# Routed expert slots written out on all engines, their rows gathered whole and turned in quarters

### What is the reference?

```python
def _expert(h, g, u, d):
    return jnp.einsum('...i,hi->...h', silu(h @ g.T) * (h @ u.T), d)
...
def _L0_ffn_ref(x, sg, su, sd, rg, ru, rd, wr, rb):
    H, I, E_ROUTED, TOP_K = (256, 704, 7, 2)
    B, S = (4, 512)
    shared_out = _expert(x, sg, su, sd)
    probs = softmax(x @ wr.T + rb, axis=-1)
    scores, idx = jax.lax.top_k(probs, TOP_K)
    scores = scores / scores.sum(axis=-1, keepdims=True)
    w = jnp.sum(scores[..., None] * one_hot(idx, E_ROUTED), axis=-2)
    out = shared_out
    for e in range(E_ROUTED):
        out = out + w[..., e:e + 1] * _expert(x, rg[e], ru[e], rd[e])
    return out
...
x = x + tanh(g_ffn[0]) * _L0_ffn_ref(_layernorm(x), ...)
```

### Which lines change?

The three loops over two slots become Python loops, so each slot's instructions stand in the program. A slot's rows are gathered by one indirect transfer of whole rows (1 KB) in place of four of pieces; sixteen transposes of 32 x 64 put the blocks where the one of 128 x 256 did. The piece numbers, `pick_lanes`, `piece_rows` and GpSimd's preparation go. Apart from the slots, the sixth turned half of the normed rows goes to bank 7, the logits come one tile of the shared up products later, and some hidden tiles are moved in VectorE's and ScalarE's order. Cut to its core:

```diff
-XN_BANK = [0, 1, 4, 5, 6, 4, 5, 6]
+XN_BANK = [0, 1, 4, 5, 6, 7, 4, 5]
...
-        pick = wp[:, :, :].rearrange("p k (q t) -> p (k q) t", q=2)
         back = bv[:, 2, 0:NSLOT]
-        piece_row = bv[:, 2, NSLOT:NSLOT + 4 * NSLOT].bitcast(U32).rearrange("p (q i) -> p q i", q=4)
-        piece_no = bv[:, 2, C - 1:C]
-        xn_pieces = xn_rows.rearrange("n (j w) -> (n j) w", w=PIECE)
+        row_at = bv[:, 2, NSLOT:2 * NSLOT].bitcast(U32)
...
             turn_xn(3)
+            shared_up(1, 1, 2)
             logits()
-            shared_up(1, 1, 2)
+            shared_up(1, 2, 3)
             turn_logits()
-            shared_up(1, 2, IT)
+            shared_up(1, 3, IT)
...
-            shared_down(2, 0, TT // 2)
-            pick_lanes()
-            shared_down(2, TT // 2, TT)
+            shared_down(2)
             shared_down(3)
...
-            with pe.Fori(1, NSLOT // 2 - 1) as i:
+            for i in range(1, NSLOT // 2 - 1):
                 turn(i * 2 + 1, 1)
                 turn(i * 2 + 2, 0)
...
-            with act.Fori(0, NSLOT // 2 - 1) as i:
+            for i in range(NSLOT // 2 - 1):
                 turn(i * 2 + 1, 1)
                 turn(i * 2 + 2, 0)
...
             def gather(i):
                 if i >= 2:
                     pool.wait_ge(S["xT_ready"], i - 1)
-                for q in range(4):
-                    pool.indirect_dma_start(out=xg[:, i % 2, q * PIECE:(q + 1) * PIECE], out_offset=None, in_=xn_pieces,
-                                            in_offset=bass.IndirectOffsetOnAxis(piece_row[:, q, i:i + 1], 0)
-                                            ).then_inc(gathered[i % 2], 16)
+                pool.indirect_dma_start(out=xg[:, i % 2, :], out_offset=None, in_=xn_rows,
+                                        in_offset=bass.IndirectOffsetOnAxis(row_at[:, i:i + 1], 0)
+                                        ).then_inc(gathered[i % 2], 16)
...
-            shared_hidden(0, 1, 2)
+            shared_hidden(0, 1, 4)
...
-            shared_hidden(0, 2, 5)
+            shared_hidden(0, 4, 5)
...
-                dve.tensor_tensor(back, result_at, back, ALU.add).then_inc(S["routed"], 1)
-
-            def piece_rows():
-
-                dve.wait_ge(S["picked"], 1)
-                dve.tensor_scalar(piece_row.rearrange("p q i -> p (q i)"), ps[:, 6, 0:4 * NSLOT], 4.0, piece_no, ALU.mult, ALU.add
-                                  ).then_inc(S["pieces_ready"], 1)
+                ins = dve.tensor_tensor(back, result_at, back, ALU.add)
+                ins.then_inc(S["routed"], 1)
+                dve.wait_ge(S["routed"], 1)
+                dve.tensor_copy(row_at, back).then_inc(S["rows_ready2"], 1)
...
             def rows_turned(i, b):
 
-                dve.wait_ge(gathered[b], (i - b) * 32 + 64)
-                dve.transpose(xgT[:, b, :, :].rearrange("p h (q r) -> p q h r", q=4),
-                              xg[:, b, :].rearrange("p (q h c) -> p q h c", q=4, h=2)).then_inc(S["xT_ready"], 1)
+                dve.wait_ge(gathered[b], (i - b) * 8 + 16)
+                for j in range(4):
+                    for r in range(4):
+                        ins = dve.transpose(xgT[j * QUARTER:(j + 1) * QUARTER, b, :, r * QUARTER:(r + 1) * QUARTER],
+                                            xg[r * QUARTER:(r + 1) * QUARTER, b, j * PIECE:(j + 1) * PIECE].rearrange(
+                                                "r (h c) -> r h c", h=2))
+                ins.then_inc(S["xT_ready"], 1)
...
-            with dve.Fori(1, NSLOT // 2 - 1) as i:
+            for i in range(1, NSLOT // 2 - 1):
                 turn(i * 2 + 1, 1, False)
                 turn(i * 2 + 2, 0, False)
```

More of the change, by code:

```diff
@@ L358, in program @@
                  "shared_load routed_load route_load up_mm silu_done h_done rest_zeros down_mm acc_done gathered0 gathered1 xT_ready "
-                 "copied up2_mm silu2_done h2_done down2_mm y_ready scattered based routed pick_ready picked pieces_ready").split()
+                 "copied up2_mm silu2_done h2_done down2_mm y_ready scattered based routed rows_ready2").split()
         S = {n: sem(n) for n in names}
@@ L383, in proj_bank, with xn_bank @@
             return (ps[:, 4, 0:C], ps[:, 5, 0:C], ps7[:, 0:C], ps[:, 2, 0:C], ps[:, 3, 0:C], ps[:, 6, 0:C])[t % NPROJ]
+        def xn_bank(n):
+            return ps7[:, :] if XN_BANK[n] == 7 else ps[:, XN_BANK[n], :]
         def down_bank(tb, t):
@@ L932, in turn_xn @@
                         pe.wait_ge(S["xn_freed"], 1 + XN_BANK.index(XN_BANK[2 * b + k]))
-                    layer_turn(ps[:, XN_BANK[2 * b + k], :], b, k).then_inc(S["xn_turned"], 1)
+                    layer_turn(xn_bank(2 * b + k), b, k).then_inc(S["xn_turned"], 1)
             def shared_up(tb, it0=0, it1=IT):
@@ L951, in shared_down @@
                 if tb == B - 1 and t0 == 0:
-                    pe.wait_ge(S["pieces_ready"], 1)
+                    pe.wait_ge(S["rows_ready2"], 1)
                 elif tb and t0 == 0:
@@ L981, in fill_table @@
                     mm.then_inc(S["table_mm"], 1)
-            def pick_lanes():
-                pe.wait_ge(S["pick_ready"], 5)
-                pe.wait_ge(S["routed"], 1)
-                for q in range(4):
-                    mm = pe.matmul(ps[:, 6, q * NSLOT:(q + 1) * NSLOT], pick[:, q, :], back, start=True, stop=True)
-                mm.then_inc(S["picked"], 1)
             def up_part(b, w, out):
@@ L1214, in xn_out @@
                     act.wait_ge(S["xn_turned"], n + 1)
-                    act.activation(xnT[:, b, n % 2, :], ps[:, XN_BANK[n], :], ACT.Copy).then_inc(S["xn_freed"], 1)
+                    act.activation(xnT[:, b, n % 2, :], xn_bank(n), ACT.Copy).then_inc(S["xn_freed"], 1)
             def shared_silu(tb, it0=0, it1=IT):
@@ L1243, in _ @@
             xn_out(3)
+            shared_silu(1, 1, 2)
             act.wait_ge(S["logits_mm"], 1)
             act.activation(logit_rows, ps7[:, :], ACT.Copy).then_inc(S["logits_out"], 1)
-            shared_silu(1, 1, IT)
+            shared_silu(1, 2, IT)
             act.wait_ge(S["gap_ready"], 1)
@@ L1444, in _ @@
             pool.memset(hT[1][REST:P, WHOLE, :], 0.0).then_inc(S["rest_zeros"], 1)
-            pool.wait_ge(S["logits_turned"], 1)
             pool.wait_ge(S["rest_zeros"], 3)
[L1449 to L1454, removed]
             def gather(i):
@@ L1475, in _ @@
             pool.wait_ge(S["rows_out"], 32)
-            pool.wait_ge(S["pieces_ready"], 1)
+            pool.wait_ge(S["rows_ready2"], 1)
             gather(0)
@@ L1714, in _ @@
             scaled(3)
-            shared_hidden(1, 0, 1)
+            shared_hidden(1, 0, 2)
             link(dve.memset(lg[:, :, NE:E8], -3e38))
@@ L1734, in _ @@
             first_largest(lg, m1, s1)
-            shared_hidden(1, 1, 2)
+            shared_hidden(1, 2, 3)
             link(dve.scalar_tensor_tensor(out=lg[:, :, :], in0=s1[:, :, :], scalar=-3e38, in1=lg[:, :, :],
@@ L1874, in turn @@
                 result(i - 1, 1 - b, first)
-            shared_hidden(1, 2, IT)
+            shared_hidden(1, 3, IT)
             token_weights()
@@ L1889, in _ @@
             finish_table()
-            piece_rows()
             shared_out(2)
```

### Where does the old version spend its time?

How to read it: one execution, slowest core, us unless ns; L and a number is a source line. 1 busy time by engine, 2 the same in 40 slices (tenths; PEclk the granted TensorE clock), 3 DMA queues, 4 the chain that set the end, 5 groups by cost and what they waited for, 6 DMA issues and landing times.

```text
span 1325.2 us, 23729 instructions
## 1 busy us (share of the span) xinstructions
PE 1272.7 (96%) x7876; PEld 695.7 (52%) x7877; DVE 895.3 (68%) x1787; ACT 844.7 (64%) x1243; POOL 497.5 (38%) x747
## 2 busy tenths in 40 slices
PE   9999999999999999999999999989998998999997
PEld 5654333333333333333333333545688888888886
DVE  6788899999999999999999997545322222222221
ACT  4655788888888888888888888522114444444442
POOL 5666122242332422422323224210035666666662
PEclk9999999999999999999999999999999999999999
DMA  8775222433423324334233243359342222112221
GB/s 251 225 240 165 77 83 82 122 100 93 130 83 107 115 81 125 98 91 133 83 111 114 83 125 131 101 134 230 85 127 41 31 31 31 29 29 31 31 31 23
DMA packets 94904, 133.58 MB, mean 101 GB/s; under 512 B 23211, under 2 KB 58155, under 8 KB 94682
## 3 DMA queue, kind: packets, MB, share of 16 engines
q1 hardware_dynamic: 83162, 122.16, 32.3%
q0 software_dynamic: 10336, 9.97, 5.2%
q10 hardware_dynamic: 1312, 0.27, 0.1%
HBM read 84.36 MB, written 47.55 MB: 100 GB/s over the span
## 4 chain that ended last, share of the span: by engine, by line
PE 90%; issue 4%; DVE 2%; ACT 2%; DMA 1%; POOL 0%; SPq 0%; POOLq 0%; DVEq 0%; ACTq 0%
PE ps L834 18%; PE ps L995 15%; PE ps L814 13%; PE ps L710 13%; PE ps L1024 7%; PE ps L946 5%; PE ps L961 3%; PE ps L817 3%; PE ps L788 3%; PE ps L722 2%; PE ps L718 2%; PE ps L714 1%; PE ps L802 1%; PE ps L791 1%; PE ps L922 1%
## 5 line engine op out<-in xcount | busy, mean ns | idle before, releaser
L1525 DVE TENSOR_REDUCE mx<-ps 128x1 f32<-128x512 f32 (+3 forms) x960 | 594.0, 652 | 45.2 <-PE ps L710 18.1
L1187 ACT ACTIVATE arena<-ps 128x1024 f32<-128x1024 f32 (+1 forms) x512 | 480.2, 988 | 66.3 <-PE ps L814 58.7
L834 PE MATMUL ps<-arena 128*32 128x512 f32 (+3 forms) x2048 | 272.3, 565 | 0.8 <-ACT rowst L1125 0.4
L1405 POOL TENSOR_SCALAR_AFFINE_SELECT arena<-arena 128x128 f32<-128x128 f32 x256 | 74.8, 292 | 490.2 <-ACT arena L1187 483.9
L995 PE MATMUL ps<-work,arena 128*128 128x128 f32 x1672 | 205.2, 277 | 25.5 <-issue 25.1
L995 PEld LDWEIGHTS ps<-work,arena 128*128 128x128 f32 x1672 | 197.2, 192 | 35.6 <-issue 33.5
L710 PE MATMUL ps<-arena 96*128 96x512 bf16 x576 | 197.3, 382 | 2.2 <-DMA arena<-k_parts 1.7
L814 PE MATMUL ps<-arena 98*128 98x512 bf16 x624 | 197.8, 380 | 1.0 <-DMA arena<-rowst 0.9
L1461 POOL DMA_INDIRECT wp<-xn_rows,bv x152 | 145.7, 958 | 135.4 <-DVE bv L1836 85.1
L1264 ACT ACTIVATE arena<-arena 128x1024 f32 x76 | 78.1, 1051 | 76.4 <-remote 55.2
L834 PEld LDWEIGHTS ps<-arena 128*32 128x32 f32 x2048 | 54.1, 108 | 103.0 <-issue 86.5
(11 more groups left out here) (195 smaller groups left out, 1491.2 us busy)
## 6 DMA issues: line engine op xcount, KB each, us to landing
o_parts<-work SPq DMA_DIRECT2D x63, 256.0 KB, 3.2
arena<-in_experts SPq DMA_DIRECT2D x56, 176.0 KB
arena<-k_parts SPq DMA_DIRECT2D x48, 198.1 KB, 3.2
arena<-k_parts SPq DMA_DIRECT2D x48, 132.1 KB, 2.9
arena<-in_experts SPq DMA_DIRECT2D x7, 768.0 KB
k_parts<-work SPq DMA_DIRECT2D x16, 300.0 KB, 3.7
q_parts<-work SPq DMA_DIRECT2D x12, 384.0 KB, 3.5
arena<-q_parts SPq DMA_DIRECT2D x48, 96.0 KB, 2.2
```

The lines of the kernel that those rows point to most:

```text
L834: mm = pe.matmul(ps[32 * q:32 * q + VW, 6, first:T], vst[:, r % VR, TT + kt if cross else kt, :], pr[:, c0:c0 + T - first], start=(phase = ...
L1187: act.activation(pr[:, c0:c0 + n], ps[:, 2 * (g % 2):2 * (g % 2) + 2, :].rearrange("p b n -> p (b n)")[:, 0:n], ACT.Exp, scale=SCALE).then ...
L1405: pool.affine_select(out=exps, in_=exps, pattern=[[1, P]], compare_op=ALU.is_ge, fill=0.0, base=0, channel_multiplier=-1).then_inc(S["mask ...
L1525: return dve.tensor_reduce(m, out, AX_X, ALU.max)
```

### How fast was the old version?

| | |
|---|---|
| median of 3 runs | 1329.51 us (1326.69 to 1330.72) |
| the profiled execution, its span | 1326.92 us, 1325.2 us |
| TensorE busy in the span | 1272.7 us (96%) |
| VectorE, ScalarE, GpSimd busy | 895.3 (68%), 844.7 (64%), 497.5 us (38%) |
| TensorE busy from 880 to 940 us | 57.51 of 60 us |
| TensorE, VectorE, ScalarE, GpSimd busy from 1100 to 1200 us | 91.18, 23.39, 42.32, 63.70 of 100 us |
| granted TensorE clock there | 1.00 |
| gathers (L1461) | 152, mean 958 ns |
| shares of the chain that ended last | PE 90%, issue 4%, DVE 2%, ACT 2%, DMA 1% |

### What was predicted before the run?

The prediction took TensorE to bound the routed slots. From 1329.5 us it took 32 for loop gaps and 2 ahead of slot 0, giving about 1296 us, between 1285 and 1321.

### Did it help?

Change in run time: -3.3%.

The kernel after took 1285.61 us (median of 4 runs, 1283.51 to 1286.97); the kernel before, beside it, 1328.41 us. The ratio is 0.9674 (95% interval 0.9655 to 0.9692), a gain of 42.8 us.

A forecast was written before the change was run, and what follows sets the result against it.

The forecast's parts named there:

- TensorE bounds the slots, and a slot's own passes take 7.50 us: Routed slots: 44 up passes in 4.91 us and 12 down passes in 2.59 us; no slower engine behind TensorE.
- The gaps are the price of the loop's jump back, in the first slot behind the branch: Odd slot's up passes: 2.3 us of issue gaps per two-slot turn, read as the branch's price, absent when written out.
- The gathers leave GpSimd shorter, off the path: GpSimd in the slots: the changed gathers shorten its work, which was taken to be off the path; no gain priced.
- Nearly all of the 33 us in the slots go: 17 loop turns: some 33 us over the slots' own passes, nearly all to go; 32 us entered the sum.
- The some 4 us that the prediction left to the last slot's dependent waits: Last slot: about 4 us of dependent waits, part of the 38.6 us over, claimed to stay.
- Two more microseconds ahead of slot 0: Ahead of slot 0: picking products (0.98 us) leave TensorE's order; reordered turns and logits may save another microsecond.
- Sixteen transposes of about 3 us fit into VectorE's free time: VectorE, each slot: sixteen transposes at 0.15 to 0.2 us, about 3 us, free before the rows are due.
- The way to the other side: written-out slots stall like slot 0: 37 written-out slots each losing 1.4 us: 52 us instead of the loop's 33, about 1347 us; slower given 0.09.

### Why was the prediction right in its size and wrong in its cause?

The main cause of the measured outcome is the number of gathers that GpSimd issues: one a slot in place of four. With four gathers of pieces put back into the kernel after, and nothing else, it took 1332.9 us; with its loops put back and the single gather kept, it took 1284.12 us on the same chip, where the kernel before took 1314.95 us. Writing out the loops alone, which the prediction took for what gains, brought the kernel before there to 1308.94 us and no further. That the time, 1285.61 us, came to lie near the forecast 1296 us, at the low edge of its range of 1285 to 1321 us, was luck.

- *TensorE bounds the slots, and a slot's own passes take 7.50 us.* Right. After, two slots take 15.00 us in place of 17.30, TensorE is busy for 100 of 100 us, and each group of passes lasts as long as before (4.91 and 2.59 us).
- *The gaps are the price of the loop's jump back, in the first slot behind the branch.* This is the step that failed. The gaps were in the second slot of the loop's body (the even slots, which the prediction had run without a break) and, ahead of the loop, in straight code (slots 0 and 2). With the loops back and one gather a slot there are no gaps; with the loops written out but four gathers a slot, the kernel before went only from 1314.95 to 1308.94 us and kept its gaps. What stood in its place: while GpSimd issued gathers one behind the other, the semaphore that tells that up passes are done rose 3.5 to 6.5 us late, ScalarE and VectorE waited for it, and then TensorE itself stopped issuing. The delay follows the gathers in every trace: from 1100 to 1200 us the semaphore rose over 0.5 us late after 11 to 20 of some 35 groups of up passes in the four kernels with four gathers a slot (the kernel before, the same with its loops written out, and the kernel after with four gathers of pieces or with three small gathers more), and never over 0.02 us late in the four with one or two. That gathers bring this about is shown; by what path inside the chip they do is not, nor whether the late rises cause TensorE's pauses or both have one source.
- *The gathers leave GpSimd shorter, off the path.* GpSimd's own time was off the path, as forecast: fills that kept it busy for 73.21 of 100 us changed nothing (1284.46 us). Its gathers were not, as they held back another engine. The prediction took "off the path" from busy shares and looked no further.
- *Nearly all of the 33 us in the slots go.* The slots gave 37.1 us: 34.1 from the start of slot 3 to that of slot 37 (289.20 us before, 255.12 after), 2.6 in slot 2 and 0.5 in slots 0 and 1. The some 4 us that the prediction left to the last slot's dependent waits were not there: in the chain before, the last slot's passes follow one another without a break (1305.23 to 1315.54), as they do after. The sum came out near because the right gaps were counted and the change happened to remove their cause by another of its parts.
- *Two more microseconds ahead of slot 0.* It was 4.5 between these two executions; on another chip, slot 0 began at 990.26 us in the kernel before with its loops written out and at 987.85 in the kernel after with its loops put back, 2.4 us apart. The count of tokens begins 3.6 us earlier (903.39 before, 899.79 after): with a tile of shared up products moved ahead of the logits, TensorE no longer waits about 3 us for ScalarE there (882.32 to 885.38 in the chain before). The picking products gave 0.9. Neither was tried alone.
- *Sixteen transposes of about 3 us fit into VectorE's free time.* They take 3.97 us a slot, a third more, and fit.
- *The way to the other side: written-out slots stall like slot 0.* They do, as the kernel before with its loops written out shows, but only with four gathers a slot, and those went with the same change. Slot 0's gap, named as evidence against the loop, was the hint to follow.

The Trainium skill, in "Runtime: NRT & Kernel Launch", section "Instruction fetch mechanics", says that a taken branch to a target outside of the pages at hand forces a fetch and a stall. Here the loops cost nothing: put back, they left 1284.12 us, and the trace of that run has no fetch on the instruction queue (q8) that the written-out kernel uses every 15 us or so, between 1013.8 and 1267.5 us. Such a stall did not arise here; the gaps of the kernel before stood without a fetch on that queue, too, between 1018.6 and 1308.9 us.

### What carries over to other kernels?

A gap that the profile calls "issue" on one engine may be the work of another. Before a cause is named, see whether the gaps follow the code (each behind a branch) or the clock of something else, and whether other engines wait at the same moment for an update that should long have come. Gathers issued by GpSimd were priced by the transfer here, not by the byte: take as many bytes as can be with each, and mend the layout on an engine that has time.

### What did the runs show of the hardware that had not been expected?

- Four gathers and a scatter a slot, issued up to nine or ten in a row, held TensorE's semaphore updates back, by 3.5 and 6.5 us in the turn shown, and cost TensorE 4.6 to 10.3 of 100 us in issue gaps; two gathers and a scatter cost nothing.
- A gather's time on GpSimd hardly depends on what it moves: 864 ns for 32 pieces, 958 for 128 pieces of 256 bytes, 996 for 128 rows of 1 KB.
- The kernel with stalls differs from chip to chip: the kernel before took 1328.41 us on one and 1314.95 and 1316.06 on the others, while the kernels without stalls lie between 1281.68 and 1285.61 us everywhere. That it is the stalls that differ is likely but not shown, as the kernel before has a trace from one chip alone.
